# Middle stage of a transformer layer with routed experts: reciprocal root by Newton steps on DVE, row shifts all on DVE, output projections issued two chunks ahead

## The chip, the core and the metric

The kernel runs on one core of a Trainium2 chip. Its engines are PE (TensorE, matmuls and transposes), DVE (VectorE), ACT (ScalarE), POOL (GpSimd) and SP (SyncE, which only issues DMAs). The engines run their own instruction streams and meet at semaphores. The metric is the device time of one execution in microseconds, lower is better; a number for a kernel is the median of its runs.

## The reference

The layer takes x (2 batches, 2048 tokens, 256 features) and a condition c. With mod = silu(c) @ wmod, cut into shifts, scales and gates, it computes

```
h = layernorm(x) * (1 + ca) + sa
x = x + ga * attention(h)                      # 16 heads of 16, full softmax over 2048 keys
h = layernorm(x) * (1 + cb) + sb
probs = softmax(h @ gate_w.T + gate_b)         # 8 experts, the two highest are taken
cw[e] = probs[0] or probs[1], for the experts taken (the first two columns of probs)
x = x + gb * sum_e cw[e] * (relu(relu(h @ w1[e] + b1[e]) @ w2[e] + b2[e]) @ w3[e] + b3[e])
```

The layer norms divide by sqrt(variance + 1e-5). Everything is float32.

## The kernel before

It has three stages. The **first** normalises x, makes q, k and v and runs attention, in 32 steps; it ends with the reciprocals of the softmax sums (`reciprocal_of` on DVE, `spread_reciprocal` on SP, `join` on POOL). The **middle stage**, which the change touches, adds the output projection to x, does the second layer norm, the gate and the choice of experts, and scatters each token's row twice, once for each of its experts, into the DRAM array `sorted_rows`, ordered by expert. The **expert stage** cuts `sorted_rows` into 23 slots of 512 rows, loads rows and weights for each slot (`load_rows`, `load_weights` on SP), runs three layers and adds the result to the output with indirect DMAs from POOL (L1634). Its row loads wait until all scatters have landed (`rows_out`).

The middle stage works on 4 chunks of 512 tokens of both batches, that is 8 tiles of 128 tokens in each chunk (`CT` = 8). The order of work on each engine is written out by hand.

PE, before: `project_out(0)`, then for each chunk c `project_out(c + 1)` (32 matmul instructions into PSUM banks 4 to 7, after DVE has read the chunk before out of them), `back(c)` (transposes of the normalised rows `z_tile`, L790; gate matmuls, L798; transposes of the logits, L803) and `rank(c)` (matmuls on `picked` that count, for each token, the earlier tokens of its experts; L810 to L815).

DVE: `proj_add(0)`, then for each chunk `modulate_rows(c)` (L1328: z times 1 + cb into `hrow`, once for each batch; from chunk 2 on it first waits on `rows_out`, because `hrow` has two buffers and the scatter of chunk c - 2 reads this one), `shift_rows(c)` (L1320: adds sb), `proj_add(c + 1)` (L1292 adds the projection to x, L1298 and L1304 make mean and variance, L1306 adds 1e-5, then the root), `choose(c)` (L1335 to L1361: softmax, two highest, `picked`, tags) and `place_rows(c)` (L1366 to L1371: row numbers into `idx`, the running count in `base_at`). After chunk 3 it makes the table of slots (L1387 to L1411), for which the weight loads wait.

The root is made in two parts: ACT takes the square root of the variance (`third_root`, L1014; the function is in another ACT table than Exp, so a table load can come ahead of it, and another ahead of the Exp of L1048), and DVE takes the reciprocal and one Newton step (L1308 to L1312). L1313 makes -mean * rstd for ACT's `second_centred` (L1028), which writes `z_tile`.

The shift of the rows is shared: DVE adds sb to the rows of batch 1, POOL to those of batch 0. POOL's `send_rows(c)`, after that shift (L1607), copies the token numbers into the rows (L1608), waits for `rows_shifted`, the tags and `idx`, and issues the 16 indirect DMAs of the chunk (L1615), 8 tiles times 2 experts.

Of the kernel before, what the change touches and what calls it, by code (L numbers as in the profile page):

```python
# [25 lines left out]
B, S, H = 2, 2048, 256  # L26
HEADS, HD = 16, 16
EXPERTS = 8
EPS = 1e-5
FLOOR = 0.25  # L30
KC = H // P
CHUNK = 512
CHUNKS = S // CHUNK
TILES = CHUNK // P
# [47 lines left out]
def build(nc, x, cols, rows, wmod, wqkv_t, wout_t, gate_t, w1, w2, w3, b3, ident, tri_b, ones_b, token, out):  # L82
# [12 lines left out]
    with ctx:  # L95
# [524 lines left out]
        def _(pe):  # L620
# [144 lines left out]
            def project_out(c):  # L765
                pe.wait_ge(ctx_done, JOINS - CHUNKS + c + 1)
                if c == 0:
                    pe.wait_ge(wog_ready, B)
                    pe.wait_ge(acc_out, STEPS)
                for b in range(B):  # L770
                    if c:
                        pe.wait_ge(proj_read, (c - 1) * B + (b + 1))
                    for t in range(TILES):
                        for k in range(KC):
                            at = c * CHUNK + t * P
                            last = mm(ps[:, 4 + 2 * b + t // 2, (t % 2) * H:(t % 2 + 1) * H],
                                      ctx_t[:, b, k, at:at + P], wog[:, b, k, :],
                                      start=(k == 0), stop=(k == KC - 1))
                    last.then_inc(proj_mm, 1)

            def back(c):
                if c:
                    pe.wait_ge(gl_copied, c)
                    pe.wait_ge(gl_read, c)
                    pe.wait_ge(rank_read, c)
                for b in range(B):
                    pe.wait_ge(z_ready, c * B + (b + 1))
                    for k in range(KC):
                        for t in range(TILES):
                            last = nc.tensor.transpose(ps[:, 2 * b + k, t * P:(t + 1) * P],  # L790
                                                       z_tile[c % 2][b][:, t, k * P:(k + 1) * P], idf[:, :])
                    last.then_inc(ht_mm, 1)

                pe.wait_ge(ht_ready, (c + 1) * (B * KC))
                for b in range(B):
                    for k in range(KC):
                        n = b * KC + k
                        last = mm(ps[GW * n:GW * (n + 1), 0, :], gatew[:, k, :], hc_t[b][:, k, :],  # L798
                                  start=True, stop=True)
                last.then_inc(gate_mm, 1)  # L800
                pe.wait_ge(gl_copied, c + 1)
                for t in range(TILES):
                    last = nc.tensor.transpose(ps[:, 1, t * P:(t + 1) * P], gate_sb[:, t * P:(t + 1) * P], idf[:, :])  # L803
                last.then_inc(gl_mm, 1)
# [12 lines left out]
                last.then_inc(rank_mm, 1)  # L817

            project_out(0)
            for c in range(CHUNKS):  # L820
                if c + 1 < CHUNKS:
                    project_out(c + 1)
                back(c)
                rank(c)


# [75 lines left out]
        def _(act):  # L902
# [106 lines left out]

            act.wait_ge(xr_done, STILES)  # L1010

            def third_root(c):
                act.wait_ge(var_ready, c + (2 * CHUNKS + 1))
                nc.scalar.activation(std, var, ACT.Sqrt).then_inc(std_ready, 1)  # L1014

            def second_centred(c):
                act.wait_ge(nmr_ready, CHUNKS + c + 1)
                if c == 1:
# [28 lines left out]
                act.wait_ge(logits_less, c + 1)  # L1047
                nc.scalar.activation(gate_p, gate_p, ACT.Exp).then_inc(gate_exp, 1)  # L1048

            third_root(0)  # L1050
            for c in range(CHUNKS):
                second_centred(c)
                gate_in(c)
                if c + 1 < CHUNKS:
                    third_root(c + 1)
                gate_exponent(c)


# [34 lines left out]
        def _(dve):  # L1093
# [3 lines left out]
            def step(ins):  # L1097

                ins.then_inc(dve_step, 1)
                count[0] += 1  # L1100
                dve.wait_ge(dve_step, count[0])
# [184 lines left out]
            def proj_add(c):  # L1286

                for b in range(B):
                    dve.wait_ge(proj_mm, c * B + (b + 1))
                    for u in range(2):  # L1290
                        xt = xs[:, b, c * TILES + 2 * u:c * TILES + 2 * u + 2, :]
                        last = v.tensor_tensor(xt, xt, ps[:, 4 + 2 * b + u, :].rearrange("p (t f) -> p t f", f=H),  # L1292
                                               ALU.add)
                    last.then_inc(proj_read, 1)
                dve.wait_ge(proj_read, (c + 1) * B)
                for b in range(B):
                    for t in range(TILES):
                        last = v.bn_stats(stats[:, b * TILES + t, :], xs[:, b, c * TILES + t, :])  # L1298
                step(last)
                if c:  # L1300

                    dve.wait_ge(z_ready, c * B)
                for t in range(B * TILES):
                    last = v.bn_aggr(mv[:, t, :], stats[:, t, :])  # L1304
                step(last)
                v.tensor_scalar(var, mv[:, :, 1], EPS, None, ALU.add).then_inc(var_ready, 1)  # L1306
                dve.wait_ge(std_ready, c + (2 * CHUNKS + 1))
                step(v.reciprocal(rstd, std))  # L1308
                step(v.tensor_tensor(std, rstd, rstd, ALU.mult))
                step(v.tensor_tensor(std, std, var, ALU.mult))  # L1310
                step(v.tensor_scalar(std, std, -0.5, 1.5, ALU.mult, ALU.add))
                step(v.tensor_tensor(rstd, rstd, std, ALU.mult))  # L1312
                v.scalar_tensor_tensor(nmr, mv[:, :, 0], -1.0, rstd, ALU.mult, ALU.mult).then_inc(nmr_ready, 1)  # L1313

            def rows_of(c, b):
# [1 line left out]

            def shift_rows(c):
                dve.wait_ge(hrow_mul, (c + 1) * B)
                v.tensor_tensor(rows_of(c, 1), rows_of(c, 1), on_two(mod2[:, 1, 0], TILES), ALU.add).then_inc(rows_shifted, 1)  # L1320

            def modulate_rows(c):
                if c > 1:
# [153 lines left out]
        def _(pool):  # L1477
# [125 lines left out]

            def send_rows(c):
                pool.wait_ge(hrow_mul, c * B + 1)
                r = hrow[:, c % 2, :, 0:H].rearrange("p (t b) f -> p b t f", b=B)[:, 0]
                g.tensor_tensor(r, r, on_two(mod2[:, 0, 0], TILES), ALU.add).then_inc(rows_ready, 1)  # L1607
                g.tensor_copy(hrow[:, c % 2, :, R_TOK].bitcast(u32), tok[:, c * CT:(c + 1) * CT]).then_inc(rows_ready, 1)  # L1608
                pool.wait_ge(rows_ready, (c + 1) * 2)
                pool.wait_ge(rows_shifted, c + 1)  # L1610
                pool.wait_ge(tags_ready, c + 1)
                pool.wait_ge(idx_ready, c + 1)
                for j in range(CT):
                    for k in range(2):
                        g.indirect_dma_start(sorted_rows[:, :], bass.IndirectOffsetOnAxis(idx[:, k, c, j:j + 1], 0),  # L1615
                                             hrow[:, c % 2, j, :], None).then_inc(rows_out[c % 2], 16)
# [67 lines left out]
```

## Time and profile before

| what | us |
|---|---|
| median of three timed runs | 1940.72 |
| lowest and highest of them | 1937.34, 1941.83 |
| the profiled execution | 1944.19 |
| its span, from first to last instruction | 1942.3 |
| DVE busy over the span | 1618.5 |
| PE busy over the span | 1728.7 |
| POOL busy over the span | 498.1 |

The profile is of one execution. A row of a timeline gives the start in us from the span's start, the duration in us, engine, source line and operation, what it writes and reads with the shapes, and in brackets the idle time of the engine before it and what ended that idle time. x8 means that 8 instructions are merged in the row. PE's rows named LDWEIGHTS are the loads of stationary operands. The granted clock (PEclk) is TensorE's: 1.00 is 2.4 GHz, 0.50 is 1.2 GHz. DMA share is the mean busy share of the core's 16 DMA engines. "issue" in the chain is time in which the engine waited for nothing that the profile shows.

### The profile page before, as it was taken

The page shows a single profiled execution, that of the slowest core. Times are in us where ns is not written, and L with a number is a line of the kernel's source. Part 1 is how long each engine was busy: PE and PEld are TensorE (multiplying, and loading weights), DVE is VectorE, ACT ScalarE, POOL GpSimd, SP SyncE. Part 2 cuts the span into 40 slices and gives each one's busy share as a digit, 9 for nine tenths or more (in the row PEclk, how much of TensorE's full clock was granted, in tenths as well). Part 3 has the DMA queues.
Part 4 walks back from the last instruction along what each step waited for, and adds up shares of the span by engine and source line. Part 5 has one row for each costly group of instructions (what it writes and reads, how often), then busy time and mean ns, then how long its engine had stood idle before and what let it go on. Part 6 is the DMA issues. An engine that isn't in the chain of part 4 may idle for free. (4 is left out here: it accounts for less than half of the span.)

```text
span 1942.3 us, 36527 instructions
## 1 busy us (share of the span) xinstructions
PE 1728.7 (89%) x14364; PEld 795.2 (41%) x14364; DVE 1618.5 (83%) x1997; ACT 1387.3 (71%) x2541; POOL 498.1 (26%) x564
## 2 busy tenths in 40 slices
PE   6884899999989999999999999999999641888985
PEld 3451333333333333333333333333333430777874
DVE  7867899999989999998999999999992573656664
ACT  4550488888878888887888888888889440555553
POOL 3441123212223111330000010000000177356555
PEclk8895699999989999999999999999999775999998
DMA  4548013442253342245303113100000134788884
GB/s 152 173 130 133 18 57 98 96 129 78 79 111 118 105 97 81 79 115 126 98 29 61 48 48 60 38 13 21 16 10 16 55 129 156 225 210 224 240 228 58
DMA packets 130357, 192.17 MB, mean 99 GB/s; under 512 B 21702, under 2 KB 98060, under 8 KB 125708
## 3 DMA queue, kind: packets, MB, share of 16 engines
q1 hardware_dynamic: 113708, 168.75, 31.3%
q0 software_dynamic: 16480, 21.11, 6.0%
q8 instruction: 112, 1.84, 0.4%
q14 instruction: 57, 0.47, 0.1%
HBM read 91.53 MB, written 93.29 MB: 95 GB/s over the span
## 5 line engine op out<-in xcount | busy, mean ns | idle before, releaser
L1253 DVE TENSOR_REDUCE small<-ps 128x2 f32<-128x1024 f32 x1024 | 1247.3, 1225 | 54.0 <-PE ps L705 49.3
L1001 ACT ACTIVATE t<-ps 128x512 f32<-128x512 f32 x1024 | 556.0, 595 | 96.9 <-PE ps L718 80.3
L1001 ACT ACTIVATE prob<-ps 128x512 f32<-128x512 f32 x1024 | 556.5, 597 | 76.9 <-PE ps L718 60.2
L718 PE MATMUL ps<-q,k 50*128 50x512 f32 x2048 | 535.9, 501 | 1.6 <-DMA q<-mrows 1.6
L705 PE MATMUL ps<-k,q 48*128 48x512 f32 x2048 | 443.0, 414 | 37.9 <-DVE small L1253 22.3
L718 PEld LDWEIGHTS ps<-q,k 50*128 50x128 f32 x2048 | 209.8, 184 | 433.4 <-ACT t L1001 201.8
L740 PE MATMUL ps<-t,vall 128*17 128x256 f32 x4096 | 323.6, 388 | 8.7 <-ACT t L982 8.7
L740 PE MATMUL ps<-prob,vall 128*17 128x256 f32 x4096 | 323.2, 388 | 0.6 <-ACT prob L1001 0.6
L705 PEld LDWEIGHTS ps<-k,q 48*128 48x128 f32 x2048 | 212.2, 193 | 58.1 <-DVE small L1253 41.2
L1536 POOL CAST mparts<-small 128x8 fp32r<-128x8 f32 x64 | 10.4, 191 | 840.0 <-DVE small L1260 840.0
L1634 POOL DMA_INDIRECT out<-ys,hs x92 | 150.3, 1633 | 138.7 <-DVE ys L1455 76.7
L740 PEld LDWEIGHTS ps<-t,vall 128*17 128x17 f32 x4096 | 69.1, 95 | 197.5 <-ACT t L1001 101.5
L740 PEld LDWEIGHTS ps<-prob,vall 128*17 128x17 f32 x4096 | 68.1, 95 | 188.7 <-ACT t L1001 89.5
L1064 ACT ACTIVATE ht_h<-ps 128x512 fp32r<-128x512 f32 x46 | 25.0, 596 | 128.9 <-PE ps L852 128.9
L832 PE MATMUL ps<-wx,hid_h 128*128 128x256 f32 x368 | 85.2, 301 | 21.5 <-DVE hid_l L1427 21.5
L1427 DVE TENSOR_TENSOR hid_l<-t,hid_h 128x512 fp32r<-128x512 f32 x92 | 62.6, 691 | 44.6 <-ACT t L1079 44.4
L832 PEld LDWEIGHTS ps<-wx,hid_h 128*128 128x128 f32 x368 | 67.6, 202 | 26.6 <-DVE hid_l L1427 26.6
L1570 POOL TENSOR_TENSOR call<-call,t 128x512 f32<-128x512 f32 x16 | 21.0, 1310 | 223.5 <-DMA t<-rec_rows 223.5
L1075 ACT ACTIVATE hid_h<-ps,wx 128x512 fp32r<-128x512 f32 x92 | 63.4, 689 | 19.6 <-PE ps L832 14.2
L1079 ACT ACTIVATE t<-ps,wx 128x512 f32<-128x512 f32 x92 | 62.9, 683 | 19.7 <-DVE hid_l L1427 19.7
L1419 DVE TENSOR_TENSOR ht_l<-ps,ht_h 128x512 fp32r<-128x512 f32 x46 | 29.6, 686 | 56.5 <-ACT ht_h L1064 56.5
L1615 POOL DMA_INDIRECT sorted_rows<-hrow,idx x64 | 64.8, 1012 | 34.6 <-issue 17.7
(186 smaller groups left out, 1484.3 us busy)
## 6 DMA issues: line engine op xcount, KB each, us to landing
sorted_rows<-pad_row SPq DMA_DIRECT2D x72, 520.0 KB, 6.7
wx<-w_parts SPq DMA_DIRECT2D x23, 1538.0 KB
q<-q_parts SPq DMA_DIRECT2D x192, 64.0 KB, 2.8
k<-k_parts SPq DMA_DIRECT2D x48, 256.0 KB, 9.4
hs<-sorted_rows SPq DMA_DIRECT2D x23, 520.0 KB, 4.2
q_parts<-parts SPq DMA_DIRECT2D x16, 512.0 KB, 5.7
k_parts<-parts SPq DMA_DIRECT2D x16, 512.0 KB, 7.2
raw<-w SPq DMA_DIRECT2D x24, 256.0 KB
```

The costliest lines, as they stand in the source:

```text
L705: last = mm(pair_of(i)[:, j, :], q6[h, n % 3, r, t * P:(t + 1) * P], k6[h, n // CHUNKS % 2, r, kb * CHUNK:(kb + 1) * CHUNK], start=True, s ...
L718: mm(bank_of(i, j), k6[h, n // CHUNKS % 2, r, k * P:(k + 1) * P], q6[h, n % 3, r, :], start=True, stop=True).then_inc(st_mm[j], 1)
L740: last = mm(ps[32 * j:32 * j + VW, ACC, c], vall[:, g * QUAD + j, k, :], prob[k % 2][:, j, c], start=(k == 0 and half == 0), stop=(k == ST ...
L832: last = mm(o, stationary[a](k), moving[m](k), start=(n == 0), stop=(n == 3 * KC - 1 and not more))
L1001: nc.scalar.activation(prob[k % 2][:, 2 * r + j, :], bank_of(i, j), ACT.Exp, scale=HD ** -0.5).then_inc(exp_done, 1)
L1075: nc.scalar.activation(hid_h[:, l, b, fo, :], bank, ACT.Relu, bias=bias)
L1079: nc.scalar.activation(h_full[:, j % 2, :], bank, ACT.Relu, bias=bias).then_inc(relu_out, 1)
L1253: v.tensor_reduce(mx[n % 2][:, t, r, :, kb], pair_of(i), AX.X, ALU.max).then_inc(max_done, 1)
L1419: v.tensor_tensor(ht_l[:, b, k, :], ps[:, 2 * b + k, 0:SLOT], ht_h[:, b, k, :].bitcast(f32), ALU.subtract).then_inc(ht_low, 1)
L1427: v.tensor_tensor(hid_l[:, l, b, fo, :], h_full[:, j % 2, :], hid_h[:, l, b, fo, :].bitcast(f32), ALU.subtract).then_inc(low_out, 1)
L1615: g.indirect_dma_start(sorted_rows[:, :], bass.IndirectOffsetOnAxis(idx[:, k, c, j:j + 1], 0), hrow[:, c % 2, j, :], None).then_inc(rows_o ...
L1634: g.indirect_dma_start(out, bass.IndirectOffsetOnAxis(hs[:, s % 4, t, R_TOK:R_TOK + 1].bitcast(u32), 0), ys[:, s % 2, t, :], None, compute ...
```

## The change

Three edits, all in the middle stage.

The root: ACT's `third_root` is gone. DVE takes the bits of variance + 1e-5 as an integer i, forms 0x5f3759df - 0.5 i with one tensor_scalar, reads the result as a float (a first guess of the reciprocal root) and improves it with three Newton steps of three operations each. All are waited for one by one (`step`), as are the steps before.

The shift: DVE's `shift_rows` adds sb to the rows of both batches, in two instructions; POOL's L1607 is gone, and `send_rows` waits for its token copy alone on `rows_ready`.

The projections: PE issues `project_out(0)` and `project_out(1)` first, and in chunk c `back(c)`, `project_out(c + 2)`, `rank(c)`. So project_out(2) moves from behind rank(0) to ahead of it, and project_out(3) from behind rank(1) to ahead of it.

```
--- before.py
+++ after.py
@@ -28,6 +28,7 @@
 EXPERTS = 8
 EPS = 1e-5
 FLOOR = 0.25
+RSQRT_SEED = float(0x5f3759df)
 KC = H // P
 CHUNK = 512
 CHUNKS = S // CHUNK
@@ -817,10 +818,11 @@
                 last.then_inc(rank_mm, 1)
 
             project_out(0)
+            project_out(1)
             for c in range(CHUNKS):
-                if c + 1 < CHUNKS:
-                    project_out(c + 1)
                 back(c)
+                if c + 2 < CHUNKS:
+                    project_out(c + 2)
                 rank(c)
 
 
@@ -1009,10 +1011,6 @@
 
             act.wait_ge(xr_done, STILES)
 
-            def third_root(c):
-                act.wait_ge(var_ready, c + (2 * CHUNKS + 1))
-                nc.scalar.activation(std, var, ACT.Sqrt).then_inc(std_ready, 1)
-
             def second_centred(c):
                 act.wait_ge(nmr_ready, CHUNKS + c + 1)
                 if c == 1:
@@ -1047,12 +1045,9 @@
                 act.wait_ge(logits_less, c + 1)
                 nc.scalar.activation(gate_p, gate_p, ACT.Exp).then_inc(gate_exp, 1)
 
-            third_root(0)
             for c in range(CHUNKS):
                 second_centred(c)
                 gate_in(c)
-                if c + 1 < CHUNKS:
-                    third_root(c + 1)
                 gate_exponent(c)
 
 
@@ -1303,13 +1298,12 @@
                 for t in range(B * TILES):
                     last = v.bn_aggr(mv[:, t, :], stats[:, t, :])
                 step(last)
-                v.tensor_scalar(var, mv[:, :, 1], EPS, None, ALU.add).then_inc(var_ready, 1)
-                dve.wait_ge(std_ready, c + (2 * CHUNKS + 1))
-                step(v.reciprocal(rstd, std))
-                step(v.tensor_tensor(std, rstd, rstd, ALU.mult))
-                step(v.tensor_tensor(std, std, var, ALU.mult))
-                step(v.tensor_scalar(std, std, -0.5, 1.5, ALU.mult, ALU.add))
-                step(v.tensor_tensor(rstd, rstd, std, ALU.mult))
+                step(v.tensor_scalar(var, mv[:, :, 1], EPS, None, ALU.add))
+                step(v.tensor_scalar(rstd.bitcast(i32), var.bitcast(i32), -0.5, RSQRT_SEED, ALU.mult, ALU.add))
+                for _ in range(3):
+                    step(v.tensor_tensor(std, rstd, rstd, ALU.mult))
+                    step(v.scalar_tensor_tensor(std, std, -0.5, var, ALU.mult, ALU.mult))
+                    step(v.scalar_tensor_tensor(rstd, std, 1.5, rstd, ALU.add, ALU.mult))
                 v.scalar_tensor_tensor(nmr, mv[:, :, 0], -1.0, rstd, ALU.mult, ALU.mult).then_inc(nmr_ready, 1)
 
             def rows_of(c, b):
@@ -1317,7 +1311,9 @@
 
             def shift_rows(c):
                 dve.wait_ge(hrow_mul, (c + 1) * B)
-                v.tensor_tensor(rows_of(c, 1), rows_of(c, 1), on_two(mod2[:, 1, 0], TILES), ALU.add).then_inc(rows_shifted, 1)
+                for b in range(B):
+                    last = v.tensor_tensor(rows_of(c, b), rows_of(c, b), on_two(mod2[:, b, 0], TILES), ALU.add)
+                last.then_inc(rows_shifted, 1)
 
             def modulate_rows(c):
                 if c > 1:
@@ -1603,10 +1599,8 @@
 
             def send_rows(c):
                 pool.wait_ge(hrow_mul, c * B + 1)
-                r = hrow[:, c % 2, :, 0:H].rearrange("p (t b) f -> p b t f", b=B)[:, 0]
-                g.tensor_tensor(r, r, on_two(mod2[:, 0, 0], TILES), ALU.add).then_inc(rows_ready, 1)
                 g.tensor_copy(hrow[:, c % 2, :, R_TOK].bitcast(u32), tok[:, c * CT:(c + 1) * CT]).then_inc(rows_ready, 1)
-                pool.wait_ge(rows_ready, (c + 1) * 2)
+                pool.wait_ge(rows_ready, c + 1)
                 pool.wait_ge(rows_shifted, c + 1)
                 pool.wait_ge(tags_ready, c + 1)
                 pool.wait_ge(idx_ready, c + 1)
```

## Rows read from the trace of the kernel before

**Rows 1.** The page's header.

```profile
span 1942.3 us, 36527 instructions
```

**Rows 2.** Windows: stretch, its us, busy us (instructions) per engine, granted clock, DMA share, GB/s.

```profile
1528.20:1540.50 12.30, 6.98 (x28) 4.05 (x28) 9.48 (x21) 7.53 (x13) 4.24 (x3) 0.60 0.57 184
1617.00:1647.90 30.90, 0.00 (x0) 0.00 (x0) 8.15 (x25) 0.00 (x0) 23.12 (x23) 0.50 0.55 197
```

**Rows 3.** The chain that ended last, around the last scatter: start us, us, what.

```profile
1645.36 2.54 DMA sorted_rows<-hrow,idx
...
1648.85 3.73 DMA hs<-sorted_rows
```

**Rows 4.** Timeline of POOL, 1550 to 1627 us: start, us, what [idle before, releaser].

```profile
1550.99 1.46 POOL L1615 DMA_INDIRECT sorted_rows<-hrow,idx  x1 [11.78 <-DVE idx L1369]
1552.75 2.04 POOL L1615 DMA_INDIRECT sorted_rows<-hrow,idx  x1 [0.30 <-issue]
1555.09 0.96 POOL L1615 DMA_INDIRECT sorted_rows<-hrow,idx  x1 [0.31 <-issue]
...
1572.50 2.36 POOL L1607 TENSOR_TENSOR hrow<-hrow,mod 128x1024 f32<-128x1024 f32 x1
...
1577.59 1.57 POOL L1615 DMA_INDIRECT sorted_rows<-hrow,idx  x1 [2.59 <-DVE idx L1369]
...
1598.29 2.36 POOL L1607 TENSOR_TENSOR hrow<-hrow,mod 128x1024 f32<-128x1024 f32 x1
...
1602.48 1.57 POOL L1615 DMA_INDIRECT sorted_rows<-hrow,idx  x1 [1.70 <-DVE idx L1369]
...
1623.23 2.35 POOL L1607 TENSOR_TENSOR hrow<-hrow,mod 128x1024 f32<-128x1024 f32 x1
...
1626.19 1.00 POOL L1615 DMA_INDIRECT sorted_rows<-hrow,idx  x1 [0.28 <-POOL hrow L1608]
```

**Rows 5.** Timeline of DVE in chunk 2 and the start of chunk 3.

```profile
1577.07 2.36 DVE L1328 TENSOR_TENSOR hrow<-t,mod 128x1024 f32<-128x1024 f32 x2 [0.23 <-DVE base_at L1370]
1579.47 1.26 DVE L1320 TENSOR_TENSOR hrow<-hrow,mod 128x1024 f32<-128x1024 f32 x1
...
1584.18 1.29 DVE L1292 TENSOR_TENSOR xs<-xs,ps 128x512 f32<-128x512 f32 x2 [2.17 <-PE ps L776]
...
1588.93 0.41 DVE L1306 TENSOR_SCALAR small<-small 128x8 f32<-128x8 f32 x1
...
1592.28 0.17 DVE L1313 SCALAR_TENSOR_TENSOR small<-small 128x8 f32<-128x8 f32 x1
...
1597.67 3.02 DVE L1361 COPY hrow<-gm 128x8 f32<-128x8 f32 x1
...
1601.49 0.17 DVE L1369 CAST idx<-gm 128x16 uint32<-128x16 f32 x1
...
1610.01 0.29 DVE L1335 TENSOR_REDUCE gm<-ps 128x64 f32<-128x128 f32 x1 [4.40 <-PE ps L803]
```

**Rows 6.** Timeline of DVE, the root in chunks 0 and 1.

```profile
1526.03 0.17 DVE L1306 TENSOR_SCALAR small<-small 128x8 f32<-128x8 f32 x1
...
1528.86 0.17 DVE L1313 SCALAR_TENSOR_TENSOR small<-small 128x8 f32<-128x8 f32 x1
...
1541.47 0.17 DVE L1306 TENSOR_SCALAR small<-small 128x8 f32<-128x8 f32 x1
...
1542.77 0.17 DVE L1312 TENSOR_TENSOR small<-small 128x8 f32<-128x8 f32 x1
1542.97 0.17 DVE L1313 SCALAR_TENSOR_TENSOR small<-small 128x8 f32<-128x8 f32 x1
```

**Rows 7.** Timeline of PE between the attention loop and chunk 1.

```profile
1514.11 14.05 PE L776 MATMUL ps<-wog,call 128*128 128x256 f32 x64 [0.81 <-ACT t L982]
...
1539.31 1.12 PE L803 MATMUL ps<-idf,xr 128*128 128x128 f32 x4 [0.72 <-ACT xr L1044]
1548.29 0.24 PE L810 MATMUL ps<-picked,tri 128*128 128x64 bf16 x1 [7.86 <-DVE picked L1356]
...
1548.81 10.02 PE L776 MATMUL ps<-wog,call 128*128 128x256 f32 x32
```

**Rows 8.** The DMAs of line L1615, all 64: issue to landing.

```profile
DMA to landing us min/median/max: 2.4/2.5/7.8
```

More of the change, by code:

```diff
@@ L30 @@
 FLOOR = 0.25
+RSQRT_SEED = float(0x5f3759df)
 KC = H // P
@@ L819, in _ @@
             project_out(0)
+            project_out(1)
             for c in range(CHUNKS):
-                if c + 1 < CHUNKS:
-                    project_out(c + 1)
                 back(c)
+                if c + 2 < CHUNKS:
+                    project_out(c + 2)
                 rank(c)
@@ L1010, in _ @@
             act.wait_ge(xr_done, STILES)
-            def third_root(c):
-                act.wait_ge(var_ready, c + (2 * CHUNKS + 1))
-                nc.scalar.activation(std, var, ACT.Sqrt).then_inc(std_ready, 1)
             def second_centred(c):
@@ L1305, in proj_add @@
                 step(last)
[L1306 to L1312, printed above, removed]
+                step(v.tensor_scalar(var, mv[:, :, 1], EPS, None, ALU.add))
+                step(v.tensor_scalar(rstd.bitcast(i32), var.bitcast(i32), -0.5, RSQRT_SEED, ALU.mult, ALU.add))
+                for _ in range(3):
+                    step(v.tensor_tensor(std, rstd, rstd, ALU.mult))
+                    step(v.scalar_tensor_tensor(std, std, -0.5, var, ALU.mult, ALU.mult))
+                    step(v.scalar_tensor_tensor(rstd, std, 1.5, rstd, ALU.add, ALU.mult))
                 v.scalar_tensor_tensor(nmr, mv[:, :, 0], -1.0, rstd, ALU.mult, ALU.mult).then_inc(nmr_ready, 1)
@@ L1319, in shift_rows @@
                 dve.wait_ge(hrow_mul, (c + 1) * B)
-                v.tensor_tensor(rows_of(c, 1), rows_of(c, 1), on_two(mod2[:, 1, 0], TILES), ALU.add).then_inc(rows_shifted, 1)
+                for b in range(B):
+                    last = v.tensor_tensor(rows_of(c, b), rows_of(c, b), on_two(mod2[:, b, 0], TILES), ALU.add)
+                last.then_inc(rows_shifted, 1)
             def modulate_rows(c):
@@ L1605, in send_rows @@
                 pool.wait_ge(hrow_mul, c * B + 1)
-                r = hrow[:, c % 2, :, 0:H].rearrange("p (t b) f -> p b t f", b=B)[:, 0]
-                g.tensor_tensor(r, r, on_two(mod2[:, 0, 0], TILES), ALU.add).then_inc(rows_ready, 1)
                 g.tensor_copy(hrow[:, c % 2, :, R_TOK].bitcast(u32), tok[:, c * CT:(c + 1) * CT]).then_inc(rows_ready, 1)
-                pool.wait_ge(rows_ready, (c + 1) * 2)
+                pool.wait_ge(rows_ready, c + 1)
                 pool.wait_ge(rows_shifted, c + 1)
```

3 lines of the change are left out of this document (removed).

## The prediction

> **What bounds the kernel now.** The page first: the span is 1942.3 us in an execution of 1944.19 us [rows 1]; the three timed runs have a median of 1940.72 us, 3.47 us less, so I form a difference on the trace and take it off the median. The edit touches only the stage between the attention loop (the first projections follow it at 1514.11, rows 7) and the expert stage. The windows come next, to see what lies at the end of that stage: from 1617.0 to 1647.9 us PE and ACT do nothing, DVE does 8 us of 31 and POOL is busy for 23 [rows 2]. The chain that ended last confirms it: through that stretch it is POOL's scatter of the last chunk (the indirect DMAs of L1615), one after another, then the landing of the last one at 1647.90 (1645.36 + 2.54), then the load of the sorted rows that waited for it [rows 3]. So the number to predict is when the last of four scatters starts.
>
> POOL's own timeline gives its calendar [rows 4]. A scatter is 16 indirect DMAs, spaced 1.27 us (the last 14 of scatter 0 take 1555.09 to 1572.50). Scatter 0 starts at 1550.99 and is over at 1572.50 (21.5 us), where POOL turns to its half of the row shift (L1607, 2.36 us). Then it copies the tokens (L1608) and starts scatter 1 at 1577.59, a gap of 5.1 us. The gap before scatter 2 (1598.29 to 1602.48) is 4.2 us, before scatter 3 (1623.23 to 1626.19) 3.0 us: 12.3 us of gaps, and 20.7 us each for scatters 1 and 2. The brackets say who fills what L1607 leaves of the gaps: before scatters 0, 1 and 2 POOL waited 11.78, 2.59 and 1.70 us for DVE's `idx`, before scatter 3 only for its own copy [rows 4]. So in chunks 1 and 2 DVE ends last, in chunk 3 POOL itself, and both have to get shorter.
>
> DVE's timeline for chunk 2 is the pattern of one pass [rows 5]: row products from 1577.07, shift of one half 1.26, a wait of 2.17 us for the projection, statistics, the root from 1588.93 to 1592.28, gate, and `idx` finished at 1601.66: 24.59 us. In it L1361, a copy of 8 columns that otherwise takes 0.17 us, takes 3.02: it overlaps POOL's L1607 of 1598.29 to 1600.65 [rows 4, 5].
>
> **Part 1: root on DVE.** Removed are the round trip to ACT with its table load and five DVE steps. From the start of L1306 to the start of the next step (L1313) this took 2.83 us in chunk 0, 3.35 in chunk 2 [rows 5, 6]; in chunk 1, where ACT's table was still loaded, it took 1.50 [rows 6]. New are L1306 as a waited step, the seed and nine small operations, 11 steps in all. Two such steps start 0.205 us apart (L1312 to L1313, 0.20, rows 6; I allow the rounding), so 11 x 0.205 = 2.25 us. Chunk 0: -0.6; chunk 1: +0.75; chunks 2 and 3: -1.1 each. The trace has no integer tensor_scalar on 8 columns; the nearest, L1313 and the cast L1369, take 0.17 us [rows 5], so I take the same. From above, the 0.41 us of L1306 in chunk 2 [rows 5] is the longest such step; if the seed alone took it, 0.24 us more, if all three fused sums did, 0.7. Below 0.17 nothing here goes.
>
> **Part 2: all shifts on DVE.** POOL loses L1607, 2.36 us per chunk, at the end of each scatter, and keeps what follows it, from its end at 1625.58 to 1626.19: gap 0.6 us [rows 4]. DVE gains one more L1320, 1.24 to 1.26 us [rows 5], and loses the stall of 3.02 - 0.17 = 2.85 us (the 0.17 is that of L1369 and L1313, as small). But the stall works the other way too. Where a scatter starts beside DVE's row products, its first DMA takes 1.46 or 1.57 us instead of 0.96, and in chunk 0 the second takes 2.04 [rows 4]. DVE's product operations beside scatter 1 run two in 2.36 us from 1577.07, so the first one ended at 1578.2, one DMA's length before 1579.16 [rows 4, 5]. A fourth row operation in a row can hold one more DMA: between 0 and 1.1 us per scatter for scatters 0 to 2; I take 0.5. The Trainium skill, in "SBUF — State Buffer", "Who interferes with whom", holds that a tensor_tensor takes only the read half of the shared ports, so that descriptor generation, as it infers, goes on beside it. By that rule the extra is 0; this trace's 1.46 and 2.04 us speak against it.
>
> **Part 3: projections two ahead.** DVE's waits for the projection, 2.17 us in chunk 2 [rows 5], vanish because PE now does project_out(2) while DVE normalises. In exchange rank(0) moves: PE reaches project_out(2) when back(0) ends, 1540.43 in the trace [rows 7], and rank(0) queues behind it. The projection took 10.02 us at 1548.81, where it began at the 1.2 GHz level, and 7.02 (half of 14.05) at 2.4 GHz [rows 7]. The clock after back(0)'s matmuls is the low one here too (granted clock 0.60 on average, rows 2), so I take 10.
>
> **The new calendar.** Chunk 0: normalisation ends 0.6 earlier, so back(0) ends at 1539.85 and project_out(2) at 1549.9. DVE: -0.6 + 1.24 + 0.75 = +1.4 us at the gate, so `picked`, which let rank(0) start at 1548.29, is 1.4 later, 1549.7. rank(0) starts at 1549.9, not 1548.29 [rows 7]; scatter 0 starts 1.5 us later, at 1552.5, and ends at 1552.5 + 21.5 + 0.5 = 1574.5. Chunk 1 on DVE: pass length 24.59 - 2.85 - 2.17 - 1.1 + 1.24 = 19.7 us from about 1551.8, `idx` at 1571.5. POOL is later, so scatter 1 starts at 1574.5 + 0.6 = 1575.1 and ends at 1575.1 + 20.7 + 0.5 = 1596.3. Chunk 2 has a wait that now bites: the row products of chunk 2 go into the buffer that scatter 0 reads, and may start when it has landed, 1.6 us after its last DMA ends (2.54 - 0.96; rows 3 and the unhindered DMA of 1555.09 in rows 4): 1576.1. `idx` at 1576.1 + 19.7 = 1595.8 plus the 0.82 us from there to the DMA (1601.66 to 1602.48) is 1596.6; POOL itself is ready at 1596.3 + 0.6 = 1596.9. Nearly a tie: scatter 2 starts at 1596.9 and ends at 1618.1. Chunk 3: the gate (L1335) came 8.35 us after chunk 2's `idx`, waiting for PE [rows 5]; now that is 1604.2, and gate and places, 1592.28 to 1601.66 without the 2.85 us stall, take 6.5 more: 1610.7, hidden. Scatter 3 starts at 1618.1 + 0.6 = 1618.7 instead of 1626.19: **7.5 us less**. The slot table and the loads of the first weights follow DVE's last places, some 6 us earlier; with a DMA share of 0.55 over the 30.9 us behind them [rows 2] they have room and stay hidden. From the row loads on, every transfer and wait comes in the same order, so the shift is passed on: 1940.72 - 7.5 = **1933.2 us**.
>
> With an extra of 0 per scatter, DVE's chain decides scatter 2 and the shift is 8.8 (1931.9 us). With 1.1 per scatter, three times 0.6 more than taken, it is 5.7 (1935.0 us). By the rule of "SBUF — State Buffer" alone the time would be that of extra 0.
>
> **Rivals.** (a) The new wait for landing is the bound. The indirect DMAs land after 2.5 us at the median but 7.8 at most [rows 8]. If the last one of scatter 0 is of the slow kind, chunk 2's `idx` and scatter 2 come 5.3 us later, 5.0 past POOL's own time: shift 2.5, 1938.2 us. Against it: the chunks' stores of `x` are over by then. (b) The clock does not rise during project_out(2). Wholly at 1.2 GHz it takes 14.05 us, rank(0) and all scatters come 4 us later: shift 3.5, 1937.2 us. Against it: the projection at 1548.81, after a longer pause, came to 2.4 GHz on its way (10.02 us, rows 7). (c) Slower than before: DVE's four row operations, now back to back, keep POOL's descriptor writes out for their whole 4.9 us instead of one operation. The scatters then lose 4.9 us each, against 1.56, 0.6 and 0.6 now: 3.3 + 4.3 + 4.3 = 11.9 instead of my 1.5, so 7.5 - 10.4 = -2.9, 1943.6 us. It turns to a loss from 3.0 us per scatter beyond now (7.5 + 1.5, by three). For it: the two held DMAs of chunk 0; against it: the first of these got through while L1328 was followed at once by the next. The skill's page "SBUF — State Buffer" ("SBUF: two separate sides") describes such a starved descriptor writer for DVE's two-port copies; none of these four operations is a copy. (d) The expert stage, 290 us of DMA-heavy work, does not just shift; this can cost or give a few us either way.
>
> **Chances.** Forecast 0.64, of which 0.15 for row operations that hold no further DMA; (a) 0.08; (b) 0.11; (c) 0.08; (d) 0.09. One measurement can tell about 0.2% (3.9 us) from no change. Faster by more: the forecast, some of (b), part of (d): 0.75. Slower by more: the far end of (c) and of (d): 0.07. Same: 0.18. Range: the forecast's own is 1931.9 to 1935.0 by its bounds, 1930.5 to 1936.5 with the 1 to 3 us that runs of this kernel differ; taking in (b) and most of (a), 1930.0 to 1938.0.
>
> **What would show it.** After: no table load between 1514 and 1645; L1607 gone; gaps between scatters of 0.6 us; no copy of 3 us on DVE; DVE idle some 4 us before chunk 2's row products, for a landing; rank(0) at about 1550 right behind the 32 matmuls of project_out; scatter 3 from 1618. I am wrong if indirect DMAs beside DVE's row work take over 2 us each in a series, if `idx` of chunk 1 or 2 comes after POOL is free, or if the distance from the last landing to the end is no longer 1942.3 - 1647.9 = 294.4 us.

## The result and the profile after

| | before | after |
|---|---|---|
| median of 9 runs each, taken together | 1941.83 us | 1934.45 us |
| ratio, 95% interval | | 0.9946 (0.9923 to 0.9969) |
| profiled execution | 1944.19 us | 1934.45 us |
| its span | 1942.3 us | 1932.6 us |

Faster, by 7.4 us between the medians and by 6 to 15 us by the interval; 1933.2 was forecast. The ratio is taken over fast runs and leaves out one of after (1956.87 us, at a granted clock of 0.923 where the others had 0.931 to 0.939). The page's header, which answers to [rows 1], and the chain around the last scatter, which answers to [rows 3]:

```profile
span 1932.6 us, 36537 instructions
```

```profile
1642.87 2.44 DMA sorted_rows<-hrow,idx
...
1647.44 5.01 DMA hs<-sorted_rows
```

The last scatter lands at 1645.31 (1642.87 + 2.44), where it was 1647.90. That is only 2.6 us of a span that is 9.7 shorter, so the execution has to be cut into three parts before it says anything. **The part before** the middle stage ends where the first projection starts: 1514.11 before [rows 7], 1517.93 after. **The middle**, from there to the start of the last scatter, was 1626.19 - 1514.11 = 112.08 us and is 1623.85 - 1517.93 = 105.92 us. **The tail**, from the end of the last scatter's last DMA to the end of the span, was 296.0 and is 288.8 us. So this pair of profiles has +3.8 in attention, -6.2 in the middle, -7.2 in the expert stage (and -0.2 in the last scatter itself). The edit touches the middle alone; the forecast for it was -7.5. All starts called *from the first projection* below are counted in this way.

POOL's timeline after, which answers to [rows 4]:

```profile
1538.38 1.64 POOL L1566 TENSOR_TENSOR call<-call,t 128x512 f32<-128x512 f32 x1 [41.76 <-DMA t<-rec_rows]
1539.97 1.19 POOL L1602 COPY hrow<-tok 128x8 uint32<-128x8 uint32 x1
1557.08 1.46 POOL L1609 DMA_INDIRECT sorted_rows<-hrow,idx  x1 [15.92 <-DVE idx L1365]
1558.85 2.04 POOL L1609 DMA_INDIRECT sorted_rows<-hrow,idx  x1 [0.31 <-issue]
...
1578.62 0.21 POOL L1602 COPY hrow<-tok 128x8 uint32<-128x8 uint32 x1
1579.11 0.97 POOL L1609 DMA_INDIRECT sorted_rows<-hrow,idx  x1 [0.28 <-POOL hrow L1602]
1580.39 1.91 POOL L1609 DMA_INDIRECT sorted_rows<-hrow,idx  x1 [0.31 <-issue]
...
1583.87 1.96 POOL L1609 DMA_INDIRECT sorted_rows<-hrow,idx  x1 [0.31 <-issue]
...
1601.54 0.97 POOL L1609 DMA_INDIRECT sorted_rows<-hrow,idx  x1 [0.28 <-POOL hrow L1602]
1602.81 1.80 POOL L1609 DMA_INDIRECT sorted_rows<-hrow,idx  x1 [0.30 <-issue]
...
1606.18 1.96 POOL L1609 DMA_INDIRECT sorted_rows<-hrow,idx  x1 [0.30 <-issue]
...
1623.85 0.97 POOL L1609 DMA_INDIRECT sorted_rows<-hrow,idx  x1 [0.28 <-POOL hrow L1602]
```

The first row is the join of the attention output, the second the token copy; L1607 of before is gone. Scatter 0 starts 39.15 us from the first projection (36.88 before) and takes 21.5 us again. The gaps between the scatters are 0.5 us each (1578.62 to 1579.11) in place of 5.1, 4.2 and 3.0, and before scatters 1 to 3 POOL waits for nothing but its own copy. But scatters 1 and 2 take 21.9 and 21.8 us in place of 20.7: in each, two DMAs take 1.8 to 2.0 us in place of 0.96.

DVE's timeline after, chunk 0 and chunk 2, which answers to [rows 5, 6]:

```profile
1537.67 3.43 DVE L1315 TENSOR_TENSOR hrow<-hrow,mod 128x1024 f32<-128x1024 f32 x2
...
1546.95 0.17 DVE L1301 TENSOR_SCALAR small<-small 128x8 f32<-128x8 f32 x1
1547.15 0.17 DVE L1302 TENSOR_SCALAR small<-small 128x8 int32<-128x8 int32 x1
...
1549.16 0.17 DVE L1307 SCALAR_TENSOR_TENSOR small<-small 128x8 f32<-128x8 f32 x1
...
1580.22 2.36 DVE L1324 TENSOR_TENSOR hrow<-t,mod 128x1024 f32<-128x1024 f32 x2 [3.92 <-DMA sorted_rows<-hrow,idx]
1582.62 2.37 DVE L1315 TENSOR_TENSOR hrow<-hrow,mod 128x1024 f32<-128x1024 f32 x2
1584.92 2.47 DVE L1287 TENSOR_TENSOR xs<-xs,ps 128x512 f32<-128x512 f32 x4
...
1590.84 0.17 DVE L1301 TENSOR_SCALAR small<-small 128x8 f32<-128x8 f32 x1
...
1593.11 0.17 DVE L1307 SCALAR_TENSOR_TENSOR small<-small 128x8 f32<-128x8 f32 x1
...
1600.02 0.17 DVE L1365 CAST idx<-gm 128x16 uint32<-128x16 f32 x1
...
1602.54 2.36 DVE L1324 TENSOR_TENSOR hrow<-t,mod 128x1024 f32<-128x1024 f32 x2 [2.28 <-DMA sorted_rows<-hrow,idx]
```

The root takes 2.21 us (1546.95 to 1549.16) and 2.27 (1590.84 to 1593.11), the integer seed L1302 (1547.15) 0.17 like the others. The copy that took 3.02 us is short again. The new wait stands at 1580.22: 3.92 us for the landing of scatter 0, and 2.28 at 1602.54. In chunk 0 the two shifts take 3.43 us where later pairs take 2.36: the second of them starts at 1538.81, 0.4 us after POOL's join (1538.38 to 1540.02), and takes 2.3 us. Before, the one shift on DVE began at 1534.40, ahead of the join (1534.97), and took 1.22. No run takes the join away, so its part in this is read from the coincidence alone.

PE after, which answers to [rows 7]:

```profile
1517.93 14.05 PE L777 MATMUL ps<-wog,call 128*128 128x256 f32 x64 [0.81 <-ACT t L984]
...
1542.59 1.12 PE L804 MATMUL ps<-idf,xr 128*128 128x128 f32 x4 [0.72 <-ACT xr L1042]
1543.50 8.37 PE L777 MATMUL ps<-wog,call 128*128 128x256 f32 x32
1554.48 0.20 PE L811 MATMUL ps<-picked,tri 128*128 128x64 bf16 x1 [2.62 <-DVE picked L1352]
```

project_out(2) runs behind back(0) and takes 8.37 us (granted clock 0.84); it ends at 1551.87, and rank(0) starts only at 1554.48, behind DVE's `picked`. So PE is not last there.

### The profile page after: what moved, and what is told of

It reads as the page before. It is cut to its first block and busy times, and to the rows that moved or that the text cites. A ratio compares the mean times of both kernels' runs of the same rounds, so it can differ in the third digit from the quotient of the medians.

```text
span 1932.6 us, 36537 instructions
## 1 busy us (share of the span) xinstructions
PE 1733.2 (90%) x14364; PEld 795.6 (41%) x14364; DVE 1618.0 (84%) x2021; ACT 1378.9 (71%) x2531; POOL 492.1 (25%) x560
## 5 line engine op out<-in xcount | busy, mean ns | idle before, releaser
L1532 POOL CAST mparts<-small 128x8 fp32r<-128x8 f32 x64 | 10.5, 193 | 843.6 <-DVE small L1255 843.6
L834 PE MATMUL ps<-wx,hid_h 128*128 128x256 f32 x368 | 85.1, 301 | 21.5 <-DVE hid_l L1423 21.5
```

What stands on the lines that cost most here:

```text
L834: last = mm(o, stationary[a](k), moving[m](k), start=(n == 0), stop=(n == 3 * KC - 1 and not more))
```

## The experiments

Every kernel ran with a profile; where a ratio is given it was also timed against the kernel before on the same chip. Runs 5 to 8 were executed once, with the profile. The tail is the time from the end of the last scatter's last DMA to the end of the span. "Last scatter" is counted from the first projection.

| kernel | last scatter | tail | ratio (95%) |
|---|---|---|---|
| before | 112.08 | 296.0 | |
| before, again | 109.66 | 292.1 | 1.0034 (1.0005 to 1.0062) |
| after | 105.92 | 288.8 | 0.9946 (0.9923 to 0.9969) |
| after, again | 104.84 | 289.1 | 0.9971 (0.9952 to 0.9990) |
| after, third | 105.87 | 293.1 | 0.9963 (0.9937 to 0.9990) |
| 1. after, root on ACT | 105.74 | 294.9 | 0.9986 (0.9952 to 1.0020) |
| 2. after, one shift on POOL | 110.41 | 292.9 | 0.9980 (0.9952 to 1.0009) |
| 3. after, PE's order of before | 105.92 | 299.1 | 0.9963 (0.9930 to 0.9996) |
| 4. after, chunk 0's shifts on POOL | 103.13 | 293.4 | 0.9983 (0.9949 to 1.0017) |
| 5. before, shifts on DVE | 108.22 | 293.5 | |
| 6. before, root on DVE | 110.52 | 297.6 | |
| 7. before, projections two ahead | 110.36 | 290.3 | |
| 8. after, no shift at all | 99.79 | 294.7 | |
| 9. 4 and 3 together | 103.19 | 294.5 | 0.9958 (0.9939 to 0.9976) |

**1. The root back on ACT.** The edit takes the three Newton steps out and restores what was there:

```diff
+            def third_root(c):
+                act.wait_ge(var_ready, c + (2 * CHUNKS + 1))
+                nc.scalar.activation(std, var, ACT.Sqrt).then_inc(std_ready, 1)
...
-                for _ in range(3):
-                    step(v.tensor_tensor(std, rstd, rstd, ALU.mult))
...
+                step(v.reciprocal(rstd, std))
```

> The changed kernel with the root given back to ACT (square root with its table load, then reciprocal and one Newton step on DVE); shifts and projections as changed. Measure: start of the last scatter, counted from the first projection, 112.1 us before and 105.9 after. Theory A (POOL's chain of scatters bounds the stage from the first scatter on, so only what delays scatter 0 or outlasts POOL counts): DVE gets 0.6 us longer in chunk 0 and 0.75 shorter in chunk 1 ahead of scatter 0, 1.1 longer in chunks 1 and 2, of which POOL's slack hides all but about 0.5: last scatter at 106.4, time within 1 us of the changed kernel. Rival (DVE's chain bounds): 1.1 us in each of two chunks come through, 108. On the tail from the end of the last scatter to the end (296.0 before, 288.8 after): theory N, it differs from run to run for reasons outside the change and lies anywhere between 285 and 300; theory E, the change made it shorter, and it is 289 here again.

The last scatter came at 105.74. DVE's waits in chunks 1 and 2 of this kernel:

```profile
1562.53 0.20 DVE L1310 RECIPROCAL small<-small 128x8 f32<-128x8 f32 x1 [0.28 <-ACT small L1016]
...
1575.20 2.36 DVE L1332 TENSOR_TENSOR hrow<-t,mod 128x1024 f32<-128x1024 f32 x2 [4.37 <-DMA sorted_rows<-hrow,idx]
...
1586.26 0.20 DVE L1310 RECIPROCAL small<-small 128x8 f32<-128x8 f32 x1 [0.28 <-ACT small L1016]
...
1597.58 2.36 DVE L1332 TENSOR_TENSOR hrow<-t,mod 128x1024 f32<-128x1024 f32 x2 [3.09 <-DMA sorted_rows<-hrow,idx]
```

DVE waits 0.28 us for ACT's root, not the 1.9 to 2.1 of before: with the projections ahead, ACT is through with the gate by then and its table load lies in its idle time (1558.62 to 1559.90, and then ACT waits 2.39 us for DVE). The root costs DVE 1.5 us this way, less than the Newton steps' 2.25. The waits for the landing are longer by about as much (4.37 and 3.09 us against 3.92 and 2.28 after). Theory A, and its 0.5 us was not there either: where the other two parts are in, the first is worth nothing that shows beside the spread of after's own three profiles (104.84 to 105.92).

**2. One shift back on POOL.**

```diff
-                for b in range(B):
-                    last = v.tensor_tensor(rows_of(c, b), rows_of(c, b), on_two(mod2[:, b, 0], TILES), ALU.add)
+                v.tensor_tensor(rows_of(c, 1), rows_of(c, 1), on_two(mod2[:, 1, 0], TILES), ALU.add)
...
+                g.tensor_tensor(r, r, on_two(mod2[:, 0, 0], TILES), ALU.add).then_inc(rows_ready, 1)
```

> The changed kernel with the shift of batch 0 given back to POOL; root and projections as changed. Theory A: POOL's 2.36 us come back into three gaps (+7.1), against 2.2 us that DVE wins ahead of scatter 0 and 1 us less of held indirect DMAs: last scatter at 110.1 from the first projection, some 4 us over the changed kernel, so 1938 to 1939 if that stood at 1934.5. Rival (the stall of DVE behind POOL's shift was the main cost, 2.85 us in each of chunks 1 to 3): POOL's time would be hidden and only the stalls would come back; DVE has 2 to 4 us of slack now, so the last scatter would be at 106 to 107. Tail: 285 to 300 by theory N, 289 by theory E.

110.41 against 110.1. POOL in this kernel, gaps before scatters 1 and 2:

```profile
1576.85 2.36 POOL L1601 TENSOR_TENSOR hrow<-hrow,mod 128x1024 f32<-128x1024 f32 x1
1579.13 1.22 POOL L1602 COPY hrow<-tok 128x8 uint32<-128x8 uint32 x1
1580.63 1.67 POOL L1609 DMA_INDIRECT sorted_rows<-hrow,idx  x1 [0.28 <-POOL hrow L1602]
...
1601.41 2.35 POOL L1601 TENSOR_TENSOR hrow<-hrow,mod 128x1024 f32<-128x1024 f32 x1
...
1605.19 1.67 POOL L1609 DMA_INDIRECT sorted_rows<-hrow,idx  x1 [0.28 <-POOL hrow L1602]
```

No wait for `idx` stands in them: the gap of 3.8 us is L1601's 2.36, a token copy stretched to 1.22 and the issue. DVE has finished long before (it waits 5.0 us for the landing). So POOL's own work is on the path, not DVE's stall, and it costs 4.5 to 5.6 us against the three profiles of after.

**3. PE's order of before.**

```diff
             project_out(0)
-            project_out(1)
             for c in range(CHUNKS):
+                if c + 1 < CHUNKS:
+                    project_out(c + 1)
                 back(c)
-                if c + 2 < CHUNKS:
-                    project_out(c + 2)
                 rank(c)
```

> The changed kernel with PE's order of before (project_out one chunk ahead, behind the ranks). Theory A: scatter 0 starts where it does now, since picked, not PE, is last there; DVE waits about 3 us for the projection in chunk 1, of which POOL's slack of 2.2 us hides most: last scatter at 106.6 to 107.4, 1 us over the changed kernel. Rival (the projections two ahead are what brings the gain): waits of 3.7 and 2.2 us come through, last scatter at 111 to 112. Tail: 285 to 300 by theory N, 289 by theory E.

105.92, the same as after to the hundredth. DVE in chunks 1 and 2:

```profile
1559.08 1.29 DVE L1286 TENSOR_TENSOR xs<-xs,ps 128x512 f32<-128x512 f32 x2 [1.41 <-PE ps L777]
...
1575.43 2.36 DVE L1323 TENSOR_TENSOR hrow<-t,mod 128x1024 f32<-128x1024 f32 x2 [2.20 <-DMA sorted_rows<-hrow,idx]
...
1581.84 1.29 DVE L1286 TENSOR_TENSOR xs<-xs,ps 128x512 f32<-128x512 f32 x2 [0.45 <-PE ps L777]
...
1597.75 2.36 DVE L1323 TENSOR_TENSOR hrow<-t,mod 128x1024 f32<-128x1024 f32 x2 [1.59 <-DMA sorted_rows<-hrow,idx]
```

The waits for the projection are back (1.41 us in chunk 1, 0.45 in chunk 2), and the wait for the landing is shorter by about as much. The rival fell; of the 1 us that theory A allowed, nothing came through in the sum. The equality to the hundredth is chance, though. POOL's scatters 1 and 2 were 0.16 us shorter each, and its gap before scatter 2 was 0.78 us instead of 0.50: `idx` ended at 1596.16 and the scatter started 0.80 us later, the distance that a scatter keeps to `idx` when it waits for it (0.82 in before, chunk 2). So `idx` was last there. In after's profile `idx` ended at 1600.19 and the scatter started at 1601.54, which leaves DVE 0.5 us. What DVE does ahead of the landing is hidden, but what it does between the landing and `idx` has only this room.

**4. Chunk 0's shifts on POOL, which idles there.**

```diff
             def shift_rows(c):
+                if c == 0:
+                    return
...
+                if c == 0:
+                    pool.wait_ge(hrow_mul, B)
+                    for b in range(B):
+                        r = hrow[:, 0, :, 0:H].rearrange("p (t b) f -> p b t f", b=B)[:, b]
+                        g.tensor_tensor(r, r, on_two(mod2[:, b, 0], TILES), ALU.add).then_inc(rows_ready, 1)
```

> The changed kernel, but in chunk 0 alone both shifts are on POOL, which is idle there for 16 us; from chunk 1 on DVE does both. Theory A: DVE loses two row operations and their 0.96 us stall ahead of scatter 0 (3.4 us), but rank(0) then waits for the projection (2.3 us of slack): scatter 0 at 36.6 to 36.9 instead of 39.2 from the first projection, last scatter at 103.5, 2.4 us under the changed kernel. Rival (DVE's chain or the wait for landing bounds later chunks): the last scatter stays at 105.9. Tail: 285 to 300 by theory N, 289 by theory E.

```profile
1539.73 4.67 POOL L1608 TENSOR_TENSOR hrow<-hrow,mod 128x1024 f32<-128x1024 f32 x2
...
1554.80 1.46 POOL L1617 DMA_INDIRECT sorted_rows<-hrow,idx  x1 [10.26 <-DVE idx L1367]
```

POOL does both shifts in 4.67 us of its idle time, scatter 0 starts at 36.52 and the last at 103.13: -2.6 and -2.8 against after. What shortens the way to scatter 0 goes through to the last scatter in full.

**5 to 7. Each part alone.** Three kernels, each the kernel before with one part of the change. Run 5 (shifts), run 6 (root) and run 7 (projections):

```diff
+                for b in range(B):
+                    last = v.tensor_tensor(rows_of(c, b), rows_of(c, b), on_two(mod2[:, b, 0], TILES), ALU.add)
+                last.then_inc(rows_shifted, 1)
...
-                g.tensor_tensor(r, r, on_two(mod2[:, 0, 0], TILES), ALU.add).then_inc(rows_ready, 1)
```

```diff
-            third_root(0)
...
+                step(v.tensor_scalar(rstd.bitcast(i32), var.bitcast(i32), -0.5, RSQRT_SEED, ALU.mult, ALU.add))
+                for _ in range(3):
```

```diff
             project_out(0)
+            project_out(1)
             for c in range(CHUNKS):
-                if c + 1 < CHUNKS:
-                    project_out(c + 1)
                 back(c)
+                if c + 2 < CHUNKS:
+                    project_out(c + 2)
                 rank(c)
```

> The kernel before with only the second part: both shifts on DVE, POOL copies and scatters. Start of the last scatter counted from the first projection (112.1 before, 105.9 after). Theory A (the shift on POOL's path is nearly the whole gain, the other two parts only shorten a DVE chain that POOL would hide): scatter 0 at 39.0; DVE's extra shift lies inside its old waits for the projection in chunks 1 and 2, so scatter 1 at 62.8, scatter 2 at 84.8, last scatter at 107.1: five of the six us. Rival (the three parts add): each a third, 110.

> The kernel before with only the first part: the root on DVE. Theory A: DVE's idx is last ahead of scatters 1 and 2 there, so 1.1 us in each come through, scatter 0 comes 0.15 later: last scatter at 110.0 from the first projection. Rival (without the shift's removal nothing is gained, POOL bounds): 112.

> The kernel before with only the third part: projections two ahead. Theory A: rank(0) waits behind project_out(2), scatter 0 0.5 to 2 us later (37.4 to 38.9); DVE's waits for the projection (3.7 us in chunk 1, 2.2 in chunk 2) vanish, POOL with its shift of 2.36 us becomes last: last scatter at 110.4 from the first projection. Rival (what is saved in chunks 1 and 2 goes through in full): 107 to 108.

Measured: 108.22, 110.52 and 110.36. The kernel before itself came at 112.08 and 109.66, so parts 1 and 3 alone are not told from nothing; the shift alone is 1.4 to 3.9 us. Run 5 misses theory A's 107.1 by 1.1 us (scatter 2 came at 86.09, not at 84.8), run 6 the expected 110.0 by 0.5, and run 7 has 110.4 but its scatter 0 at 36.78, earlier than the 37.4 to 38.9 expected: project_out(2) took 8.08 us there. Run 5 lacks 2.3 us of the full change, and its POOL timeline says where (scatters 2 and 3):

```profile
1613.22 1.60 POOL L1615 DMA_INDIRECT sorted_rows<-hrow,idx  x1 [1.77 <-DVE idx L1371]
...
1634.86 0.21 POOL L1608 COPY hrow<-tok 128x8 uint32<-128x8 uint32 x1
1635.35 0.97 POOL L1615 DMA_INDIRECT sorted_rows<-hrow,idx  x1 [0.28 <-POOL hrow L1608]
```

Scatter 2 still waited 1.77 us for `idx` (scatter 1: 1.59), scatter 3 did not. With the shift off POOL, DVE is last again, and either of the other parts, it does not matter which (runs 1 and 3), takes that away.

**8. No shift.** sb is left out of the scattered rows.

```diff
-                for b in range(B):
-                    last = v.tensor_tensor(rows_of(c, b), rows_of(c, b), on_two(mod2[:, b, 0], TILES), ALU.add)
-                last.then_inc(rows_shifted, 1)
+                v.nop(nofuse=True).then_inc(rows_shifted, 1)
```

> The changed kernel without any shift of the rows (sb is left out of the scattered rows; the output is not the reference's for that). Tests what holds single indirect DMAs for 1.9 to 2.0 us instead of 0.96. Theory L (a DMA that starts beside a running row operation of DVE is held to its end): with two row operations instead of four, one DMA is held per scatter instead of two, scatters 1 and 2 take 20.9 us instead of 21.9, scatter 0 20.5 instead of 21.5; scatter 0 starts at 36.6 from the first projection (rank behind the projection), last scatter at 100.4. Rival D (the DMAs are held by the queue or by other transfers): scatters 1 and 2 stay at 21.9 us, last scatter at 103.3.

POOL and DVE at the start of scatter 1:

```profile
1574.73 0.97 POOL L1607 DMA_INDIRECT sorted_rows<-hrow,idx  x1 [0.28 <-POOL hrow L1600]
1576.00 1.81 POOL L1607 DMA_INDIRECT sorted_rows<-hrow,idx  x1 [0.30 <-issue]
1578.12 0.96 POOL L1607 DMA_INDIRECT sorted_rows<-hrow,idx  x1 [0.30 <-issue]
```

```profile
1575.74 2.36 DVE L1322 TENSOR_TENSOR hrow<-t,mod 128x1024 f32<-128x1024 f32 x2 [4.87 <-DMA sorted_rows<-hrow,idx]
```

Scatters 1 and 2 took 20.79 and 20.77 us, scatter 0 20.45, the last scatter came at 99.79: theory L. The one long DMA started at 1576.00, after DVE's row operation (1575.74), and took 1.81 us; that operation, half of 2.36 us, ended at 1576.9, 0.9 us before the DMA did. The evidence is scatter 0: it has one held DMA here and two in each of the 13 other profiles, where it takes 21.48 to 21.54 us. Scatters 1 and 2 prove less, since the second profile of after holds one DMA in each with all four operations in place (below).

**9. Runs 4 and 3 together**, both edits as above.

> The changed kernel with chunk 0's shifts on POOL and PE's order of before: root and the shifts of chunks 1 to 3 on DVE. Theory A: scatter 0 starts right behind picked, 1.1 us earlier than with PE's new order (35.4 from the first projection instead of 36.5), POOL's chain hides the projections' waits; last scatter at 102.0, 3.9 us under the changed kernel and 10.1 under the kernel before: ratio to before 0.9948 if the time follows the last scatter. Rival: DVE's waits for the projection in chunk 1 come through now that POOL is earlier: last scatter at 103 to 105.

103.19, not 102.0, and scatter 0 at 36.36: PE's order again made no difference. The number lies in the rival's range, but not for the rival's reason: before scatters 1 to 3 POOL waited for nothing but its own copy. The gain that I saw in it, 1.1 us ahead of scatter 0, was not there, because in run 4 rank(0) had to wait only 0.4 us for the projection.

**The same kernels again.**

> The changed kernel itself, for the spread. Theory N (attention and expert stage vary from run to run for reasons outside the change): last scatter at 105.9 from the first projection again, tail anywhere from 288 to 300, and the ratio to before nearer to 1 - 6.2/1943 = 0.9968 than the 0.9946 measured first. Theory E (the change also shortens the expert stage by 7 us): tail at 289 again, ratio 0.993 to 0.995.

> The kernel before under a name of its own, for the spread: ratio 1.000, last scatter at 112.1 from the first projection, tail from 288 to 300 by theory N, 296 by theory E.

> The changed kernel a third time. Its first two profiles had a tail (end of the last scatter to the end) of 288.8 and 289.1 us, while kernels with the same expert stage and nearly the same middle stage had 293.4 to 299.1. Theory N (chance): the tail is near the mean of all, 294, more likely over 291 than under. Theory E2 (this one program has a shorter expert stage, for whatever reason): 289 once more. Last scatter at 104.8 to 105.9 from the first projection in either case; ratio to before 0.996 to 0.998 by N, 0.993 to 0.996 by E2.

The tails are the last column but one of the table: over all 14 profiles 288.8 to 299.1 us, with a mean of 293.6 and a standard deviation of 2.9, and kernels with the same last scatter (after, runs 1 and 3) have both ends. The start of the first projection goes from 1513.2 to 1523.2, and to 1527.1 in run 5, whose granted clock was 0.925 where the others had 0.929 to 0.936. The after kernel had 288.8, 289.1 and 293.1. The third tail speaks for theory N, and the -7.2 and +3.8 us of the first pair of profiles are no effect of the change that the runs can show. Nor can the runs exclude one: after's three tails have a mean of 290.3, those of the eleven other profiles one of 294.5, and three are few. That stays open. The kernel before under its own name came out at 1.0034 (1.0005 to 1.0062): the intervals are too narrow by something, and no ratio here tells 0.3% by itself.

The middle of the changed kernel moves as well, and its second profile (104.84) shows how. POOL in scatter 1 and at the start of scatter 2, and DVE's row products beside scatter 1:

```profile
1585.56 0.97 POOL L1609 DMA_INDIRECT sorted_rows<-hrow,idx  x1 [0.30 <-issue]
...
1589.36 1.96 POOL L1609 DMA_INDIRECT sorted_rows<-hrow,idx  x1 [0.30 <-issue]
...
1606.48 0.97 POOL L1609 DMA_INDIRECT sorted_rows<-hrow,idx  x1 [1.04 <-DVE idx L1365]
```

```profile
1585.67 2.42 DVE L1324 TENSOR_TENSOR hrow<-t,mod 128x1024 f32<-128x1024 f32 x2 [4.17 <-DMA sorted_rows<-hrow,idx]
```

The landing of scatter 0 released DVE 1.87 us after the last issue had ended, 1.60 us in the first profile. So the row products began just after an issue (1585.67 after 1585.56), where in the first profile they began just before one (1580.22 before 1580.39). Only one DMA was held in scatter 1, and one in scatter 2: they took 20.95 and 21.03 us in place of 21.9 and 21.8. Most of that came through, but not all: `idx` was now last ahead of scatter 2, by 0.8 us. This is the near tie that the forecast had there.

The middle of the kernel before moves too, 112.08 or 109.66. Its second profile shows DVE's stall behind POOL's shift, which was 3.00 and 3.02 us in the first, at other instructions and shorter:

```profile
1572.31 2.37 DVE L1367 TENSOR_TENSOR gm<-gm 128x128 f32<-128x128 f32 x1
...
1596.41 2.71 DVE L1369 CAST idx<-gm 128x16 uint32<-128x16 f32 x1
```

These are L1367 (0.29 us elsewhere) and L1369 (0.17). The shorter stall is not all of the 2.4 us: DVE's first waits for the projection in the two chunks were also shorter, 0.80 and 1.10 us where the first profile has 1.51 and 2.17.

## Why the prediction was right

**What bounds.** That POOL's chain of scatters leads to the expert stage, and that the start of the last scatter is the number to predict, held: run 4 moved scatter 0 by 2.6 us and the last by 2.8.

**Root.** 11 steps, 2.25 us forecast, 2.21 and 2.27 measured. Right in size, but I took its -1.1 us in chunks 1 and 2 as gain in the sum for DVE's pass, and with the others in it was worth nothing that run 1 could show.

**Shifts.** The gaps fell by 10.8 us (12.3 to 1.5; 10.5 forecast), and by 7.7 us in the second profiles of both kernels (9.9 to 2.2). This is the gain. The held DMAs were mis-sized for the first profile: 0.5 us per scatter taken, and they were 0.0, 1.2 and 1.1 us, at or just over the bound of 1.1 that I kept for the range. In the second profile of the same kernel they were 0.0, 0.3 and 0.3. The reason is one of phase: scatters 1 and 2 start before DVE's row work, which waits for a landing, and by when that comes one or two DMAs each meet the start of a DVE operation and are held for nearly all of it. The single 0.5 that I took could not say this. The Trainium skill ("SBUF — State Buffer", "Who interferes with whom") infers that a tensor_tensor doesn't keep descriptors from being written. For the issues of these indirect DMAs the trace does not agree, and it decides: after and run 8 show issues of 1.46 to 2.04 us at every scatter but the last, and scatter 0 has one instead of two of them with two operations less.

**Scatter 0.** Forecast 1.5 us later, measured 2.3. The shift's term of 1.24 us was mis-sized: it was 2.2, since both shifts together took 3.43 us. The second of them overlaps POOL's join, a contention of the kind that I had read in the old copy of 3.02 us, at a place where I did not look for it; that the join is the cause is argued, not tested.

**Projections.** Rank(0) was to be held to 1549.9 by project_out(2) at 10 us; it took 8.37, and `picked` was last by 2.6 us. Rival (b) was off. So rank(0) came later by DVE's doing, not by PE's, against the forecast. The waits removed from DVE's pass did not count in the sum (run 3).

**Sum.** -7.5 forecast; -10.8 (gaps) + 2.3 (scatter 0) + 2.4 (held DMAs) = -6.1, measured -6.16 in the first pair; over all profiles of the two kernels 105.5 against 110.9, -5.3. Rival (a) fell: the wait for the landing came, as forecast (3.92 us for "some 4"), and stayed inside POOL's time in the first and third profiles of after; in the second `idx` outlasted POOL by the 0.8 us told above. Rival (c) fell: of four operations in a row one or two hold a DMA each, for one operation and not for the row of them. Case (d), the expert stage that does not just shift, is what moved the single profile by 7 us; the stage differs by up to 10 us between profiles in any case.

Two of the signs of being wrong that I had named came up. The distance from the last landing to the end was 287.3 us (1932.6 - 1645.31) and not 294.4; as kernels with the same expert stage have tails from 288.8 to 299.1, that sign tests nothing. And `idx` of chunk 2 came after POOL was free in the second profile.

The three comparisons of the medians give -7.4, -6.0 and -5.0 us, which is the size of the middle's change; the first ratio's 0.9946 stands for more than was gained. That the first of them lies within 0.1 us of the forecast 7.5 is luck: the middle gave 5.3 to 6.2, and the kernel before against itself differs by 3.3 us in the medians (1948.13 and 1944.85).

**A better version**, by the middle stage, is run 9 or 4: the last scatter 2.7 us earlier than in after's first profile. By time nothing is shown: run 9's 0.9958 (0.9939 to 0.9976) is not told from the three ratios of after, and run 4's 0.9983 (0.9949 to 1.0017) not even from the kernel before.

## What to carry to other kernels

Where one engine issues a long row of DMAs and another prepares them, work out for each chunk which of the two is last; an edit to the other is worth nothing for as long as it is not last, which here was a matter of 0.5 us in chunk 2, and two edits on the same slack (here root and projections) are not added. Work that is moved to clear such an engine is not free of it: look for the operations on both sides that will run beside each other, in every chunk, the first above all. When the difference of two spans is more than the edited stage shows, cut the execution at fixed events and run the same kernel several times before you explain the rest.

## What the runs showed that I had not expected

An indirect DMA's issue that begins while DVE works on a row operation (two SBUF tensors of 128x1024) is held. Over all 14 profiles, every one that begins 0.06 to 1.01 us into such an operation ends 0.83 to 0.94 us after the operation does, so that it takes up to 2.04 us instead of 0.96. One that begins within 0.03 us of the operation's start goes free (0.96 to 0.98 us). So does one beside DVE's additions that read PSUM (after, the issues at 1561.19 and 1586.13 beside L1287: 0.96 us). By this, 0.3 us in the time of a landing decides whether one DMA or two are held, about 1 us per scatter. A token copy of 0.2 us on POOL takes 1.2 us beside row operations of DVE (after at 1539.97, run 2 at 1579.13). The stage before the edit, identical in all kernels, differs by 10 us from run to run at nearly the same granted clock (1513.2 to 1523.2), the expert stage by 10.
